# Recommendation tower on one core: ids by pair in long runs, three early picks of the next pair, one-hot ring by chunks, another order of loads

### What does this kernel compute?

```python
# ids (2048, 27); tables of 1000 to 125000 rows x 128; W_top1 (367, 512), W_top2 (512, 256), W_top3 (256, 1)
e = jnp.stack([tbl_0[ids[:, 0]], ..., tbl_26[ids[:, 26]]], axis=1)     # (2048, 27, 128)
dot = jnp.einsum('bnd,bmd->bnm', e, e)
z = dot.reshape(2048, 27 * 27)[:, [i * 27 + j for j in range(1, 27) for i in range(j)]]   # 351 products
h = jnp.concatenate([z, dense_ctx], axis=1)                            # + 16 contexts
h = jnp.maximum(h @ W_top1 + b_top1, 0.0)
h = jnp.maximum(h @ W_top2 + b_top2, 0.0)
y = h @ W_top3
```

### What was edited?

- The ids are stored in DRAM by tile, then feature, then sample, so that a broadcast of half a pair's features reads two runs of 1280 bytes per partition instead of five of 512 bytes. The first broadcast waits for the store of the first eight tiles alone. The casts of ids go by series of features.
- The one-hots lie in a ring of 28 chunks instead of three buffers of 10 chunks.
- The first three picks of pair i + 1 stand between the four product parts of tile 1 of pair i, and the last part follows them; before, two parts of layer 2 and layer 3 of pair i - 1 stood there and the last part followed the next pair's first pick. Layers 2 and 3 of pair i - 2 now stand between the later picks of pair i.
- Only table 0 is loaded before the first broadcast of ids. W2, W3 and the biases are requested before tables 7 to 9; the ids of pair 1 (first half) before W1, which waits for seven tables to be split instead of ten; the second half of the ids in the middle of W1's loads.
- Three more one-hots of the next pair are made between the copies of products, and pair 1's are made from the end of pair 0 on.

```diff
-PICKED = (0, 4, 5, 6, 12, 17, 18, 24, 26, 25)
+PICKED = (0, 6, 5, 12, 18, 24, 4, 17, 26, 25)
-NHOT = 3
+RING = 28
+HOT = [sum(VC[:k]) for k in range(NPICK)]
+HOT_PAIR = sum(VC)
+AHEAD = 3
...
-    ids_rows = nc.dram_tensor("ids_rows", (NPICK, BATCH), F16, kind="Internal").ap()
+    ids_rows = nc.dram_tensor("ids_rows", (TILES, NPICK, P), F16, kind="Internal").ap()
...
             def load_ids_bc(i, a):
-                sp.wait_ge(hot_made, NPICK * (i - 1) + PH * (a + 1))
-                sp.dma_start(ids_bc[:, PH * a:PH * a + PH, :],
-                             ids_rows[PH * a:PH * a + PH, 2 * P * i:2 * P * i + 2 * P].partition_broadcast(P))\
+                sp.wait_ge(hot_made, NPICK * (i - 1) + PH + a * PICKS_OF_HALF[1])
+                sp.dma_start(ids_bc[:, :, PH * a:PH * a + PICKS_OF_HALF[a], :],
+                             ids_rows[2 * i:2 * i + 2, PH * a:PH * a + PICKS_OF_HALF[a], :].partition_broadcast(P))\
...
-            load_table(1)
-
-            sp.wait_ge(ids_bc_begun, HALVES)
-            for k in range(2, min(ROOM_AFTER)):
+
+            sp.wait_ge(ids_bc_begun, 1)
+            for k in range(1, 6):
                 load_table(k)
+            sp.wait_ge(ctx_turned, 1)
+            load_table(6)
             sp.wait_ge(ctx_copied, PAIRS)
             sp.dma_start(ctx_rows, ctxT.rearrange("p i m -> p (i m)")).then_inc(ctx_rows_stored, 16)
...
+            for k in range(min(ROOM_AFTER), NPICK):
+                load_table(k)
+            for a in range(HALVES):
+                sp.wait_ge(ids_rows_stored[a], 16)
+            load_ids_bc(1, 0)
+            sp.wait_ge(part_v, W1_AFTER)
+            for k in range(1, BLOCKS):
+                for s in range(JS):
+                    j = JS * k + s
+                    load_w1(BASE[k], JS * k, [s], j * (j - 1) // 2)
+            load_ids_bc(1, 1)
...
             for part in range(4):
                 multiply(0, 0, part)
-            for part in range(3):
-                multiply(0, 1, part)
+                if part == 1:
+                    pick(1, 0)
+            pick(1, 1)
+            multiply(0, 1, 0)
+            multiply(0, 1, 1)
+            pick(1, 2)
+            multiply(0, 1, 2)
+            multiply(0, 1, 3)
             pe.wait_ge(w_loaded, 16 * W_DMAS)
             for i in range(1, PAIRS):
 
-                fill(i, USUAL[:1])
-                multiply(i - 1, 1, 3)
-                fill(i, USUAL[1:PHASE])
+                fill(i, USUAL[AHEAD:4])
+                if i >= 2:
+                    layer2(i - 2, 0)
+                fill(i, USUAL[4:5])
+                if i >= 2:
+                    layer2(i - 2, 1)
+                fill(i, USUAL[5:8])
+                if i >= 2:
+                    layer3(i - 2)
+                fill(i, USUAL[8:PHASE])
...
-                layer2(i - 1, 0)
-                multiply(i, 1, 0)
-                layer2(i - 1, 1)
-                multiply(i, 1, 1)
-                multiply(i, 1, 2)
-                layer3(i - 1)
-            multiply(LAST, 1, 3)
+                for part in range(AHEAD):
+                    if i < LAST:
+                        pick(i + 1, part)
+                    else:
+                        (layer2(i - 1, part) if part < C2 else layer3(i - 1))
+                    multiply(i, 1, part)
+                multiply(i, 1, 3)
...
             dve.wait_ge(ctx_rows_stored, 16)
-            for k in range(NHOT):
+            dve.wait_ge(part_v, NPICK)
+            make_hot(1, 0)
+            make_hot(1, 1)
+            copy_round_v(0, 0)
+            for k in range(2, 2 * AHEAD):
                 make_hot(1, k)
-            for h in range(2):
-                copy_round_v(0, h)
+            copy_round_v(0, 1)
```

More of the change, by code:

```diff
@@ L53 @@
 PARTS = 2
-NHOT = 3
+RING = 28
+HOT = [sum(VC[:k]) for k in range(NPICK)]
+HOT_PAIR = sum(VC)
+AHEAD = 3
 HALVES = 2
 PH = NPICK // HALVES
+PICKS_OF_HALF = [PH, NPICK - PH]
+ID_SERIES = [(0, 6, 12, 18), (5,), (24, 25, 26), (4, 17)]
+ID_COLUMN = {f: n for n, f in enumerate(f for g in ID_SERIES for f in g)}
+ID_ROWS = TILES * NPICK // HALVES
 GATHER = [(1, 2, 3), (7, 8, 9, 10), (11, 23), (13, 14, 15, 16), (19, 20, 21, 22)]
@@ L64 @@
 assert sorted([*SLOT, *PICKED]) == list(range(NF))
-USUAL = [("pick", 0, 0), ("pick", 0, 1), ("rows", 0, 0), ("pick", 0, 2), ("pick", 0, 3), ("rows", 0, 1), ("pick", 0, 4),
-         ("pick", 0, 5), ("rows", 0, 2), ("pick", 0, 6), ("pick", 0, 7), ("rows", 0, 3), ("pick", 0, 8), ("rows", 0, 4),
+USUAL = [("pick", 0, 0), ("pick", 0, 1), ("pick", 0, 2), ("pick", 0, 3), ("pick", 0, 4), ("rows", 0, 0), ("pick", 0, 5),
+         ("rows", 0, 1), ("pick", 0, 6), ("rows", 0, 2), ("pick", 0, 7), ("rows", 0, 3), ("pick", 0, 8), ("rows", 0, 4),
          ("pick", 0, 9), *(("rows", 1, g) for g in range(NTG))]
-FIRST = [("rows", 0, 0), ("pick", 0, 0), ("rows", 0, 1), ("rows", 0, 2), ("pick", 0, 1), ("pick", 0, 2), ("rows", 0, 3),
-         ("pick", 0, 3), ("rows", 0, 4), ("pick", 0, 4), ("pick", 0, 5), ("rows", 1, 0), ("pick", 0, 6), ("rows", 1, 1),
+FIRST = [("rows", 0, 0), ("pick", 0, 0), ("rows", 0, 1), ("pick", 0, 1), ("rows", 0, 2), ("pick", 0, 2), ("rows", 0, 3),
+         ("pick", 0, 3), ("pick", 0, 4), ("rows", 0, 4), ("pick", 0, 5), ("rows", 1, 0), ("pick", 0, 6), ("rows", 1, 1),
          ("pick", 0, 7), ("rows", 1, 2), ("pick", 0, 8), ("rows", 1, 3), ("pick", 0, 9), ("rows", 1, 4)]
@@ L82, in series @@
 def series(features):
-    step = features[1] - features[0]
+    step = features[1] - features[0] if len(features) > 1 else 1
     return slice(features[0], features[-1] + 1, step)
@@ L106, in build @@
         ids_all = sb("ids_all", [P, TILES, NF], I32)
-        ctx_all = sb("ctx_all", [P, TILES, CTX])
         rows = [sb(f"rows_{n}", [P, NG, D]) for n in range(BUFFERS)]
@@ L115, in build @@
         ident = sb("ident", [P, P])
-        ids_f32 = sb("ids_f32", [P, NPICK, TILES])
-        ids_f16 = sb("ids_f16", [PH * TILES, HALVES, P], F16)
-        ids_bc = sb("ids_bc", [P, NPICK, 2 * P], F16)
+        ids_f32 = sb("ids_f32", [P, TILES, NPICK])
+        ids_f16 = sb("ids_f16", [ID_ROWS, HALVES, P], F16)
+        ids_bc = sb("ids_bc", [P, 2, NPICK, P], F16)
         row_of_i32 = [sb(f"row_of_i32_{c}", [P, c], I32) for c in KINDS]
@@ L121, in build @@
         parts = [sb(f"parts_{k}", [P, PARTS, VC[k] * D], F32R) for k in range(NPICK)]
-        hot = sb("hot", [P, NHOT, max(VC), 2 * P], F32R)
+        hot = sb("hot", [P, RING, 2 * P], F32R)
         late = sb("late", [P, NI * 2 * GROUPS + JS * 2 * P + (C1 + C2) * 2 * P + JS * H1])
@@ L138, in build @@
         ctxT = late[0:CTX, 0:BATCH].rearrange("p (i m) -> p i m", i=PAIRS)
+        ctx_all = late[:, BATCH + 3072:BATCH + 3072 + TILES * CTX].rearrange("p (t c) -> p t c", t=TILES)
         small, large = min(VC) * D, max(VC) * D
@@ L146, in build @@
         ROOM_AFTER = {7: 3, 8: 4, 9: 2}
+        W1_AFTER = 7
         pE = [ps(f"pE_{n}", [P, P, 4]) for n in range(NE)]
@@ L151, in build @@
         pY = pM[0][:, 1, 0:2]
-        pI = [pM[n][0:PH * TILES, 0, 0:P] for n in range(HALVES)]
+        pI = [pM[n][0:ID_ROWS, 0, 0:P] for n in range(HALVES)]
         w_loaded = sem("w_loaded")
@@ L159, in build @@
         ids_f16_made = sem("ids_f16_made")
-        ids_rows_stored = sem("ids_rows_stored")
+        ids_rows_stored = [sem(f"ids_rows_stored_{a}") for a in range(HALVES)]
         ids_bc_begun = sem("ids_bc_begun")
@@ L290, in _ @@
                          allow_slow_non_contiguous=True).then_inc(w_loaded, 16)
+            for k in range(min(ROOM_AFTER), NPICK):
[9 more added lines that the diff above has]
+            load_ids_bc(1, 1)
+            for k in range(BLOCKS):
+                j = JS * k + 1
+                load_w1(DIAG + k, 1, [0], j * (j - 1) // 2 + JS * k)
+                j = JS * k + 2
+                load_w1(DIAG + k, 1, [1, 2], j * (j - 1) // 2 + JS * k)
+            load_w1(CTX_ROW, CTX_ROWS, [0, 1], NF * (NF - 1) // 2)
             sp.wait_ge(ctx_rows_stored, 16)
-            load_ids_bc(1, 0)
-            load_ids_bc(1, 1)
             for i in range(LAST):
@@ L366, in pick @@
                             to, parts[k][0:VP, part, D * c:D * c + D],
-                            hot[0:VP, (NPICK * i + k) % NHOT, c, :], start=(c + part == 0),
+                            hot[0:VP, (HOT_PAIR * i + HOT[k] + c) % RING, :], start=(c + part == 0),
                             stop=(c == VC[k] - 1 and part == PARTS - 1))
@@ L436, in _ @@
             for a in range(HALVES):
-                nc.tensor.transpose(pI[a], ids_f32[:, PH * a:PH * a + PH, :].rearrange("p f t -> p (f t)"),
+                half = TILES // HALVES
+                nc.tensor.transpose(pI[a], ids_f32[:, half * a:half * a + half, :].rearrange("p t f -> p (t f)"),
                                     ident[:, :]).then_inc(ids_turned, 1)
@@ L509, in make_hot @@
             def make_hot(i, k):
-                n = NPICK * i + k
-                if n >= NHOT:
```

(74 more changed lines are left out.)

### Where does the old version spend its time?

One profiled execution on the slowest core, in us unless ns is written; L12 is line 12 of the kernel. 1 busy time (PEld: TensorE's weight loads), 2 busy tenths in 40 slices (PEclk: granted clock), 3 DMA queues, 4 the chain that ended last, 5 costly groups with the idle time before them and its releaser, 6 DMA issues.

```text
span 416.5 us, 14111 instructions
## 1 busy us (share of the span) xinstructions
PE 356.3 (86%) x6154; PEld 322.8 (77%) x6154; DVE 243.7 (59%) x752; ACT 127.9 (31%) x220; POOL 261.4 (63%) x280
## 2 busy tenths in 40 slices
PE   3159668409999999999999999999999999999876
PEld 2149557309988998899888988898789887998766
DVE  3446982084992499339932994299419961860211
ACT  2233352001433242424341433143224432343200
POOL 5777557777777777777777777777777777000000
PEclk9556788558999999999999999999999999999978
DMA  6499314435443343335434543454344444300230
GB/s 165 110 241 250 80 31 114 122 108 113 107 110 81 79 114 97 85 79 120 94 84 84 122 91 83 86 123 91 81 89 104 109 83 93 59 20 3 55 52 2
DMA packets 69917, 39.73 MB, mean 95 GB/s; under 512 B 51602, under 2 KB 63069, under 8 KB 69840
## 3 DMA queue, kind: packets, MB, share of 16 engines
q1 hardware_dynamic: 58153, 20.02, 22.9%
q0 software_dynamic: 8704, 17.84, 16.2%
q10 hardware_dynamic: 2999, 0.97, 1.2%
HBM read 33.08 MB, written 5.72 MB: 93 GB/s over the span
## 4 chain that ended last, share of the span: by engine, by line
PE 49%; DVE 31%; DMA 8%; SPq 5%; issue 4%; ACT 1%; ACTq 1%; DVEq 0%
DVE hot L517 28%; PE pE L365 16%; PE pM L408 12%; PE pG L384 10%; PE pM L420 6%; PE pE L353 4%; DMA late<-in_tbl_dram 3%; SPq L257 3%; DMA ids_bc<-ids_rows 2%; PE pM L430 2%; DVE parts L546 1%; DMA ids_rows<-ids_f 1%; DVE late L488 1%; ACT parts L623 1%; SPq L205 1%
## 5 line engine op out<-in xcount | busy, mean ns | idle before, releaser
L337 POOL DMA_INDIRECT rows<-in_tbl_dram,ids_all x272 | 260.5, 958 | 92.2 <-issue 82.0
L517 DVE TENSOR_SCALAR hot<-ids_bc,row_of 125x256 fp32r<-125x256 f16 x672 | 207.4, 386 | 22.5 <-DMA ids_bc<-ids_rows 22.5
L365 PE MATMUL pE<-hot,parts 125*128 125x256 f32 x1344 | 187.7, 298 | 24.6 <-DVE hot L517 12.7
L365 PEld LDWEIGHTS pE<-hot,parts 125*128 125x128 f32 x1344 | 174.9, 202 | 30.3 <-issue 23.0
L596 ACT COPY embT<-pE 128x256 f32<-128x256 f32 x80 | 54.6, 683 | 155.5 <-PE pE L365 110.7
L384 PEld LDWEIGHTS pG<-embT 128*26 128x26 f32 x4096 | 46.0, 106 | 36.9 <-issue 21.5
L384 PE MATMUL pG<-embT 128*26 128x26 f32 x4096 | 55.5, 194 | 21.3 <-DVE late L488 12.2
L600 ACT COPY embT<-pE 128x512 f32<-128x512 f32 (+2 forms) x80 | 52.7, 671 | 27.9 <-PE pE L353 27.9
L408 PE MATMUL pM<-late 125*128 125x256 f32 (+3 forms) x216 | 52.3, 388 | 3.6 <-DMA late<-ctx_rows 2.3
L488 DVE COPY late<-pG 128x416 f32<-128x416 f32 x16 | 9.5, 591 | 65.0 <-PE pG L384 65.0
L353 PE MATMUL pE<-ident,rows 128*128 128x128 f32 x272 | 44.1, 282 | 2.7 <-DMA rows<-in_tbl_dram,ids_all 2.6
(11 more groups left out here) (24 smaller groups left out, 45.5 us busy)
## 6 DMA issues: line engine op xcount, KB each, us to landing
scratch<-late SPq DMA_DIRECT2D x62, 84.5 KB
ids_bc<-ids_rows SPq DMA_DIRECT2D x14, 320.0 KB, 6.8
rows<-in_tbl_dram,ids_all POOLq DMA_INDIRECT x272
rows<-in_tbl_dram SPq DMA_DIRECT2D x6, 448.0 KB
late<-in_tbl_dram SPq DMA_DIRECT2D x2, 560.0 KB
late<-in_tbl_dram SPq DMA_DIRECT2D x2, 448.0 KB
ids_bc<-ids_rows ACTq DMA_DIRECT2D x2, 320.0 KB, 9.3
w_sb<-in_W_top_dram SPq DMA_DIRECT2D x1, 512.0 KB
```

The lines of the kernel that those rows point to most:

```text
L337: pool.indirect_dma_start(rows[n][:, SLOT[f], :], None, tables[f], bass.IndirectOffsetOnAxis(ids_all[:, t, f:f + 1], 0))\
L365: last = nc.tensor.matmul(to, parts[k][0:VP, part, D * c:D * c + D], hot[0:VP, (NPICK * i + k) % NHOT, c, :], start=(c + part == 0), stop= ...
L517: last = nc.vector.tensor_scalar(hot[0:VP, n % NHOT, c, :], ids_bc[0:VP, k, :], row_of[KINDS.index(VC[k])][0:VP, c:c + 1], None, ALU.is_equal)
```

### How fast was the old version?

| | before |
|---|---|
| median of 3 runs | 416.12 us (415.64 to 417.58) |
| the profiled execution, its own time | 418.43 us |
| its span | 416.5 us |
| busy, TensorE / VectorE / ScalarE / GpSimd | 356.3 / 243.7 / 127.9 / 261.4 us |
| granted TensorE clock, whole span | 0.91 |
| granted clock, 30 to 40, 60 to 70, 80 to 90, 100 to 110 us | 0.55, 0.68, 0.50, 1.00 |
| TensorE busy in the same stretches of 10 us | 9.36, 8.77, 0.30, 10.00 us |
| VectorE busy in the same stretches of 10 us | 7.96, 4.87, 5.13, 10.00 us |

### What was predicted before the run?

TensorE was taken to bound the steady pairs, with a hole before them waiting for pair 1's ids, and GpSimd as limit. 416 - 21 - 3 = 392, raised to 394 us for contention; 8 times in 10 between 384 and 405.

### Did it help?

New time over old: 0.9155, so faster.

The kernel after takes 381.87 us (median of 4 runs, 380.19 to 382.52); the kernel before, run beside it, takes 416.85 us. The ratio is 0.9155, with a 95% interval of 0.9111 to 0.9199: 35.2 us faster.

What follows compares the result with a forecast made beforehand.

Steps and rivals of the forecast that it cites:

- contention of the early loads: Start of the kernel: weights and ids requested earlier compete, raising the summed 392 us to a forecast of 394 us.
- The hole behind the weight loads: Before pair 1: early ids start its pick 9 near 97 instead of 118 us, 21 us including the shorter pair 0.
- The shorter pair 0: Pair 0: longer id runs and the new table order take 5 to 8 us off, products near 63 us.
- The steady pairs: Steady pairs: the pick order recovers at most TensorE's idle 0.8 us of 40, some 3 us over six pairs.
- GpSimd as the next limit: Gathers, 42.6 us a pair, end some 30 us before the last transposes; 21 us of gain fit, little left over.
- The way to a slower end: Table loads behind waits stretch pair 0, held copies cost TensorE over 1 us a pair: 420 us; slower 0.04.

### Why was the prediction right in direction and too small in size?

The prediction said 394 us, 384 to 405; measured were 381.87 us. It summed two gains: 21 us before the steady pairs (5 to 8 us by a shorter pair 0, the rest by closing the hole between pair 0 and pair 1) and 3 us in the steady pairs, and added 2 us for contention of the early loads, which no run shows. The trace has 12.9, 14.8 and 7.9 us in these three places, read from the starts of pick 9, the last pick of a pair.

The 35.2 us have no single cause; three waits were taken away. The largest is the hole: the ids of pair 1 were requested at 77.2 us behind the weight loads, and asking for them early, with W1 moved up, alone in the kernel before, brought it to 405.8 us (10.9 us less). Making each split of a table right before its one-hot, on top of that, brought it to 397.5 us (7.6 us more). The new order in the steady pairs is worth 8.0 us: without it the kernel after takes 390.3 us. The long runs of ids are worth 1.7 to 3.2 us. That makes 28 to 30 us; 5 to 7 us are left that no run separates (the order of the tables and weights, the ring, pair 0's order of gathered rows, and what the parts give each other). Most of the rest lies in the hole: with early ids and the new splits alone 42.4 us pass from pick 9 of pair 0 to that of pair 1, in the kernel after 36.9.

Point by point:

- **The hole behind the weight loads: right.** The prediction read that pair 1 starts late because its ids are requested only at 77.2 us, after the loads of W1. It put the products of pair 0 at 70 us before and 63 after, and 34 us from there to pick 9 of pair 1. The kernel after needs 33.4 us, from 56.8 (its first products of pair 0) to 90.2. Early ids by themselves close only 8.7 us of the 14.8; which edits close the other 6 is open.
- **The shorter pair 0: mis-sized, 5 to 8 us said, 12.9 us measured.** This is the first step that failed. The prediction credited the longer runs and the new order of tables. The runs are worth 1.7 to 3.2 us, and with the old order of the first requests the kernel took 379.8 us, no more than with the new one; the order of the tables among themselves was in no run. What it passed over stood in the edit of VectorE's list, which the printed diff does not show: each split had stood one one-hot too early (that of table 2 before the one-hot of pick 1) and now stands right before its own. Before, VectorE goes through its list in order, so the one-hot of pick 1 waited for table 2, which landed at 24.8 us, while VectorE was idle for 6.4 us in front of that table's split. Changed alone, beside the early ids, the order moved pick 9 of pair 0 from 62.3 to 56.2 us and the time by 7.6 us. Undone in the kernel after with its first requests in the old order, it cost 7.1 us (385.4 instead of 379.8 us, on another chip). Up to 3.9 us of the 12.9 are not the change's: three kernels with the old pair 0 started that pick at 62.3, 64.9 and 66.2 us.
- **The steady pairs: mis-sized, 3 us said, 8 us measured.** The failed step was that TensorE's idle 0.8 us of 40 "is all that this can give". A matmul shows as busy while it runs late behind an operand: for the same matmuls TensorE was busy 41.7 us in a pair before and 41.0 after, beside the 0.65 us of idle time that went. Idle time alone would have given 3.9 us over six pairs, near what was said; the rest had passed as busy time. VectorE made 84 one-hot chunks in one stretch of 26.3 us, at 0.31 us each, and two matmuls eat one chunk; TensorE alone needs 0.24 us for them. With half of the one-hots left out the old kernel's period fell from 42.5 to 41.3 us and its time to 408.7 us. The chain of waits had said it: 46% of the stretch from 190 to 235 us was the one-hots. In the kernel after the wait is the other way round: over the whole kernel VectorE's one-hots waited 43.1 us, in 42 waits, for TensorE's picks, and the trace shows no wait of TensorE for VectorE in the steady pairs, where the kernel before had seven (3.7 us). The Trainium skill, page "Perfetto Trace Analysis", section "Identifying the Most-Contended Engine", states that matmul busy time does not tell how near a kernel is to its limit and names the achieved share of peak FLOPs and the busy share of the weight loads instead. This case's traces agree on the second: over four whole pairs that share went from 88.7% to 91.8%, as the period fell by 3.1%.
- **GpSimd as the next limit: right, but its room was misread.** Its gathers take 1.25 us each, 42.5 us for the 34 of a pair, and TensorE's pair now takes 41.2 us, so TensorE catches up in each pair. The prediction had the gathers end some 30 us before the last transposes and start 4 to 8 us earlier, and yet said that 21 us of gain fit "with little left over"; its own numbers left room for 34 us and more. Measured: the gathers end 5.5 us earlier (348.7 us), and the last transposes start 1.2 us after that instead of 31. The kernel after with its first requests in the old order was 4.5 us ahead in the steady pairs; there TensorE waited 2.1 us for the last gather and ended only 2.0 us earlier.
- **The way to a slower end** (stretched pair 0, over 1 us a pair for the held copies of early picks) did not happen: no wait for a copy stands among TensorE's waits in the steady pairs.

### What carries over to other kernels?

Judge a steady stage by its period and by the chain of waits, not by TensorE's busy time: an engine that feeds it and has long idle stretches elsewhere in the pair can still set the pace of one phase, and spreading its work over the pair takes that away. In a start-up, read each engine's list in its order and ask of each entry whether something that is ready stands behind something that is not; moving the splits took no work away here and gave 7 us. When several waits are removed, follow one landmark (here pick 9 of each pair) through both traces: its steps add up to the gain and show which term is still owed. Do the same in two kernels that are equal up to the landmark, to see how much of a step is the execution's own.

### What did the runs show of the hardware?

- **Small runs delay what is queued behind them.** A broadcast of 320 KB in five runs of 512 bytes for each partition instead of two of 1280 let the first part of the next table be made at 18.9 us instead of 15.4, though the bytes are the same and the table was requested only 0.4 us later. The broadcasts of pairs 1 to 7 take 6.8 us to land in the kernel before (median of 14) and 3.6 us in the kernel after. Not all of that is the run length: in the kernel after with the short runs and the old first requests it is 5.2 us. The Trainium skill, page "DMA: Bandwidth & Descriptors", section "Issuing engines are not separate DMA queues", states that transfers run on the same 16 engines whichever engine issues them; the trace agrees in that ScalarE's broadcast held up SyncE's table.
- **The granted clock in the start differs between executions.** The kernel with VectorE's order put back had runs from 382.1 to 386.8 us with granted clocks from 0.956 to 0.982 over the span. In pair 0, where TensorE has gaps of up to 3 us between picks, a pick of 16 matmuls takes 3.75 us (1.2 GHz) or 2.15 us (2.4 GHz). Which of the two it gets was not the same in kernels that differ in nothing there: the pick before pick 9 took 3.75 us in the kernel before and 2.15 us with the early ids. In three kernels with the same pair 0 its pick 9 started at 62.3, 64.9 and 66.2 us, so a difference of up to 4 us at that place is within this.
